# Retention chunk: scores in row tiles, state product in column tiles, some work on other engines, and a new order

## The edit

The scores become eight products of 32 rows, head j of each group of four in rows 32j to 32j+31 and in bank j of a four-bank tile, whose banks 2 and 3 are also those of the gate and value projections. The block diagonal q goes away, and with it four copies of 32 rows on ScalarE; one copy takes q and k out. The state product becomes eight products with 32 columns of weights, each one head, in the bank of the attention output; VectorE updates a compact state with whole instructions and ScalarE copies it into the block form. q with its decay moves from VectorE to GpSimd, x1 from VectorE to ScalarE, the slot arithmetic from GpSimd to VectorE. In TensorE's order the output projection of m2 moves ahead of the value projection, and the state term of the output behind the probabilities. The second phase changes in names of semaphores and in one added instruction on the routing counts.

```diff
-        ps_v = psum("ps_v", [P, 512])
-        ps_g = psum("ps_g", [P, 512])
-        ps_s = psum("ps_s", [P, 1024])
+        ps_mix = psum("ps_mix", [P, 2048])
+        ps_g, ps_v = ps_mix[:, 1024:1536], ps_mix[:, 1536:2048]
+        ps_s = ps_mix[:, :].rearrange("p (j c) -> p j c", j=4)
...
 ScalarE, step:
+                m = Chunk(b, c, 3)
+                    act.wait_ge(s["zshift_done"], m.n + 1)
+                    act.activation(x1[:, m.par, :], z[:, m.par, :], ACT.Identity, bias=zshift[:, m.par, :],
+                                   scale=zrstd[:, m.par, :]).then_inc(s["x1_done"], 1)
...
-                    act.activation(k_t[:, m.par], ps_t[:, 2 * P:4 * P].rearrange("p (g t) -> p g t", g=2), ACT.Copy)
-                    for j in range(4):
-                        r = slice(DK * j, DK * j + DK)
-                        o = act.activation(q_diag[r, m.par, :, j, :],
-                                           ps_t[r, 0:2 * P].rearrange("p (g t) -> p g t", g=2), ACT.Copy)
-                    o.then_inc(s["t_out"], 1)
+                    act.activation(qk_t[:, m.par].rearrange("p i t -> p (i t)"), ps_t[:, :], ACT.Copy)\
+                       .then_inc(s["t_out"], 1)
...
+                m = Chunk(b, c)
+                if m.live and m.c < NC - 1:
+                    act.wait_ge(s["state_c_done"], m.b * (NC - 1) + m.c + 1)
+                    need(act, s["o_done"], m.n)
+                    for j in range(4):
+                        r = slice(DK * j, DK * j + DK)
+                        o = act.activation(state[r, 1 - m.par, :, DV * j:DV * j + DV], state_c[r, 1 - m.par, :, :], ACT.Copy)
+                    o.then_inc(s["state_done"], 1)
 TensorE, step (order before: qk, logits, state term, probs x v, v, t, gate, y, scores, counts, state product, n, x1 turned;
 after: qk, logits, probs x v, state term, y, v, t, gate, scores, counts, state product, n, x1 turned):
                     pe.wait_ge(s["t_out"], m0.n + 1)
-                    need(pe, s["probs_done"], m0.n)
+                    pe.wait_ge(s["v_out"], m0.n + 1)
+                    pe.wait_ge(s["gate_done"], m0.n + 1)
                     for g in range(2):
-                        o = pe.matmul(ps_s[:, 512 * g:512 * g + 512], k_t[:, m0.par, g, :],
-                                      q_diag[:, m0.par, g].rearrange("p j t -> p (j t)"), start=True, stop=True)
+                        for j in range(4):
+                            r = slice(DK * j, DK * j + DK)
+                            o = pe.matmul(ps_s[:, j, P * g:P * g + P], qk_t[r, m0.par, 2 + g, :], qk_t[r, m0.par, g, :],
+                                          start=True, stop=True)
...
                     pe.wait_ge(s["kfade_done"], m0.b * (NC - 1) + m0.c + 1)
                     pe.wait_ge(s["v_out"], m0.n + 1)
+                    if m1.live:
+                        pe.wait_ge(s["normed_done"], m1.n + 1)
                     for g in range(2):
-                        vg = v_pad[:, m0.par].rearrange("p (a two) (f c) -> p a (two f) c", two=2, c=DV)
-                        vg = vg[:, 2 * g:2 * g + 2, ::3, :]
-                        o = pe.matmul(ps_v[:, 256 * g:256 * g + 256], k_fade[:, m0.par, P * g:P * g + P],
-                                      vg, start=True, stop=True)
+                        for j in range(4):
+                            h = 4 * g + j
+                            o = pe.matmul(ps_o[DK * j:DK * j + DK, DV * g:DV * g + DV],
+                                          k_fade[:, m0.par, DK * h:DK * h + DK],
+                                          v_pad[:, m0.par, h, DV * (h % 2):DV * (h % 2) + DV], start=True, stop=True)
...
 VectorE, step:
-                    dve.tensor_tensor(q_fade[:, m0.par].rearrange("p g t -> p (g t)"), ps_t[:, 0:2 * P],
-                                      fade_q[:, :, :].rearrange("p g t -> p (g t)"), ALU.mult)\
...
-                    for j in range(4):
-                        r, col = slice(DK * j, DK * j + DK), slice(DV * j, DV * j + DV)
...
-                            for g in range(2):
-                                o = dve.scalar_tensor_tensor(new[r, g, col], old[r, g, col], fade_c[r, g:g + 1],
-                                                             part[:, g, :], ALU.mult, ALU.add)
+                        for g in range(2):
+                            o = dve.scalar_tensor_tensor(new[:, g, :], old[:, g, :], fade_c[:, g:g + 1], part[:, g, :],
+                                                         ALU.mult, ALU.add)
 GpSimd, step:
+                    pool.tensor_tensor(q_fade[:, m0.par], qk_t[:, m0.par, 0:2, :], fade_q[:, :, :], ALU.mult)\
+                        .then_inc(s["qfade_done"], 1)
```

More of the change, by code:

```diff
@@ L118, in moe_layer @@
         expert_in = sem("expert_in")
+        act_held, dve_held, pool_held = (sem(f"{x}_held") for x in ("act", "dve", "pool"))
         ident = const[:, 0:128]
@@ L191, in phase_one @@
         zrstd = sb("zrstd", [P, 2, 1])
+        zshift = sb("zshift", [P, 2, 1])
         x1 = sb("x1", [P, 2, D])
@@ L196, in phase_one @@
         besti = sb("besti", [P, 8], U32)
-        pick = sb("pick", [P, 2, 4])
+        limit = sb("limit", [P, TOPK * E])
         hot = sb("hot", [P, TOPK * E], BF16)
         place = sb("place", [P, TOPK * E])
-        over = sb("over", [P, 2])
-        sbase = sb("sbase", [P, 2])
-        splace = sb("splace", [P, 2])
+        over = sb("over", [P, TOPK * E])
         slot_f = sb("slot_f", [P, 2])
@@ L346, in step @@
                     need(act, s["s_done"], m.n - 1)
-                    act.activation(k_t[:, m.par], ps_t[:, 2 * P:4 * P].rearrange("p (g t) -> p g t", g=2), ACT.Copy)
-                    for j in range(4):
-                        r = slice(DK * j, DK * j + DK)
-                        o = act.activation(q_diag[r, m.par, :, j, :],
-                                           ps_t[r, 0:2 * P].rearrange("p (g t) -> p g t", g=2), ACT.Copy)
-                    o.then_inc(s["t_out"], 1)
+                    need(act, s["qfade_done"], m.b * (NC - 1) + max(m.c - 2, 0))
+                    act.activation(qk_t[:, m.par].rearrange("p i t -> p (i t)"), ps_t[:, :], ACT.Copy)\
+                       .then_inc(s["t_out"], 1)
                     act.wait_ge(s["g_done"], m.n + 1)
                     need(act, s["gated_done"], m.n - 1)
-                    act.activation(gate[:, m.par, :], ps_g[:, :], ACT.Silu).then_inc(s["gate_done"], 1)
+                    act.activation(gate[:, m.par, :], ps_g, ACT.Silu).then_inc(s["gate_done"], 1)
                     if isinstance(m.n, int) and m.n == 0:
@@ L414, in step @@
                     need(pe, s["normed_done"], m1.n)
+                    need(pe, s["state_c_done"], m1.b * (NC - 1) + min(m1.c + 1, NC - 1))
                     pe.wait_ge(s["probs_done"], m1.n + 1)
                     pe.wait_ge(s["v_out"], m1.n + 1)
-                    if m1.c > 0:
-                        pe.wait_ge(s["qfade_done"], m1.n + 1)
-                        pe.wait_ge(s["state_done"], m1.b * (NC - 1) + m1.c)
-                        for g in range(2):
-                            pe.matmul(ps_o[:, 256 * g:256 * g + 256], q_fade[:, m1.par, g, :], state[:, m1.par, g, :],
-                                      start=g == 0, stop=False, skip_group_check=True)
                     for h in range(NH):
@@ L425, in step @@
                         o = pe.matmul(ps_o[:, P * pair:P * pair + P], probs[:, m1.par, h, :], v_pad[:, m1.par, h, :],
-                                      start=(m1.c == 0 and h == 0), stop=(h == NH - 1), skip_group_check=True)
-                    o.then_inc(s["o_done"], 1)
[L428 to L448, removed]
+                                      start=h == 0, stop=(m1.c == 0 and h == NH - 1), skip_group_check=True)
+                    if m1.c > 0:
+                        pe.wait_ge(s["qfade_done"], m1.b * (NC - 1) + m1.c)
+                        pe.wait_ge(s["state_done"], m1.b * (NC - 1) + m1.c)
+                        for g in range(2):
+                            o = pe.matmul(ps_o[:, 256 * g:256 * g + 256], q_fade[:, m1.par, g, :], state[:, m1.par, g, :],
+                                          start=False, stop=g == 1, skip_group_check=True)
+                    o.then_inc(s["o_done"], 1)
                 if m2.live:
@@ L458, in step @@
                 if m0.live:
+                    need(pe, s["probs_done"], m0.n)
+                    need(pe, s["v_out"], m0.n)
+                    weights_ready(m0, 1)
+                    if isinstance(m0.n, int) and m0.n == 0:
+                        for k in ("const_in", "gw_in"):
+                            pe.wait_ge(s[k], 16)
+                        pe.wait_ge(s["small_set"], 3)
+                        pe.wait_ge(s["fixed"], 1)
+                    project(ps_v, m0, 2 * D).then_inc(s["v_done"], 1)
+                    pe.wait_ge(s["qk_sum"], m0.n + 1)
+                    need(pe, s["glo_done"], m0.n - 1)
+                    need(pe, s["t_out"], m0.n)
```

(166 more changed lines are left out.)

76 lines of the change are left out of this document (27 added, 49 removed).

## What the kernel has to compute

```python
qkv = hidden_states @ w_qkv.T
q, k = _xpos(q, k)                                   # rotary form
retention = jnp.einsum('bhtd,bhsd->bhts', q, k) * scale * dm[None]   # dm: decay**(t-s), causal
out = jnp.einsum('bhts,bhsv->bhtv', retention, v)
normed = (x - mu) / jnp.sqrt(var + EPS)              # per head
gate = jax.nn.silu(hidden_states @ w_gated.T)
y = gate * normed @ w_proj.T
x = _layernorm(x + y)                                # x1
...
logits = xf @ gate_w.T                               # top 2 experts, each with 1024 slots
h = relu(einsum('ecd,ehd->ech', de, fc1_w) + fc1_b); eo = einsum('ech,ehd->ecd', h, fc2_w) + fc2_b
x = _layernorm(x + gates-weighted sum of eo)
```

## Baseline

| what | value |
|---|---|
| time, median of 3 runs | 890.09 us (888.46 to 890.58) |
| the profiled execution's own time | 886.42 us |
| its span in the profile | 884.6 us |
| busy, TensorE / VectorE / GpSimd / ScalarE | 783.6 / 592.6 / 578.7 / 328.7 us |
| first phase, TensorE idle at its end | 0 to 425 us, then to about 470 us |
| granted clock of TensorE, whole span | 0.951 of 2.4 GHz |

### Profiler output for the unedited kernel

One profiled execution on the slowest core, in us unless ns is written; L12 is line 12 of the kernel. 1 busy time (PEld: TensorE's weight loads), 2 busy tenths in 40 slices (PEclk: granted clock), 3 DMA queues, 4 the chain that ended last, 5 costly groups with the idle time before them and its releaser, 6 DMA issues. The chain is left out here.

```text
span 884.6 us, 15831 instructions
## 1 busy us (share of the span) xinstructions
PE 783.6 (89%) x4738; PEld 670.0 (76%) x4738; DVE 592.6 (67%) x1470; ACT 328.7 (37%) x703; POOL 578.7 (65%) x839
## 2 busy tenths in 40 slices
PE   3999999999999999997305999999999999999970
PEld 2778788777878788786204899999999999999860
DVE  6678878787887878787223857575756666664461
ACT  3533434333433433332021434243434333434392
POOL 4536676777677676866612676776767676767676
PEclk9999999999999999999556999999999999999985
DMA  8313111111111111110014142535242524323642
GB/s 245 103 47 121 48 49 43 30 48 48 48 39 32 48 48 34 33 37 25 25 56 143 40 128 48 137 47 134 45 138 45 142 43 141 48 42 49 219 189 86
DMA packets 46930, 67.88 MB, mean 77 GB/s; under 512 B 7710, under 2 KB 38174, under 8 KB 44704
## 3 DMA queue, kind: packets, MB, share of 16 engines
q1 hardware_dynamic: 32928, 49.40, 16.4%
q0 software_dynamic: 13952, 17.88, 11.4%
HBM read 45.05 MB, written 22.23 MB: 76 GB/s over the span
## 5 line engine op out<-in xcount | busy, mean ns | idle before, releaser
L930 ACT ACTIVATE hidden<-ps_h,b_all 128x512 f32<-128x512 f32 x128 | 88.0, 687 | 182.0 <-PE ps_h L981 153.4
L979 PE MATMUL ps_out<-w_hi,h_hi 128*128 128x256 f32 x512 | 145.1, 283 | 1.2 <-DVE h_lo L1066 1.2
L981 PE MATMUL ps_out<-w_hi,h_lo 128*128 128x256 f32 x512 | 145.4, 284 | 0.0
L980 PE MATMUL ps_out<-w_lo,h_hi 128*128 128x256 f32 x512 | 145.3, 284 | 0.0
L1212 POOL DMA_INDIRECT acc_rows<-rows_out,acc_at_u x56 | 94.8, 1693 | 46.1 <-POOL rows_out L1209 39.7
L1064 DVE CAST h_hi<-hidden 128x512 fp32r<-128x512 f32 x112 | 54.7, 488 | 104.3 <-ACT hidden L930 103.8
L1066 DVE TENSOR_TENSOR h_lo<-hidden,h_hi 128x512 fp32r<-128x512 f32 x128 | 92.0, 719 | 28.1 <-ACT hidden L930 24.2
L979 PE MATMUL ps_h<-xg_hi,w_hi 128*128 128x512 f32 x256 | 104.0, 406 | 5.1 <-ACT hidden L930 4.4
L1209 POOL TENSOR_SCALAR rows_out<-rows_out,share_u 128x256 f32<-128x256 f32 x56 | 85.9, 1534 | 30.8 <-DVE rows_out L1171 30.8
L979 PEld LDWEIGHTS ps_out<-w_hi,h_hi 128*128 128x128 f32 x512 | 98.1, 192 | 7.5 <-DVE h_lo L1066 2.2
L980 PE MATMUL ps_h<-xg_lo,w_hi 128*128 128x512 f32 x256 | 102.2, 399 | 0.0
(11 more groups left out here) (181 smaller groups left out, 1905.6 us busy)
## 6 DMA issues: line engine op xcount, KB each, us to landing
landing<-in_w1T SPq DMA_DIRECT2D x8, 1024.0 KB, 4.8
landing<-in_w SPq DMA_DIRECT2D x8, 1024.0 KB, 7.6
xt_raw<-in_xT SPq DMA_DIRECT2D x32, 128.0 KB, 2.5
x_tok<-in_xk SPq DMA_DIRECT2D x32, 128.0 KB, 2.2
acc_rows<-x SPq DMA_DIRECT2D x32, 128.0 KB, 1.7
x_rows<-x SPq DMA_DIRECT2D x32, 128.0 KB, 1.8
acc_all<-acc_rows SPq DMA_DIRECT2D x8, 512.0 KB, 7.8
out<-acc_all SPq DMA_DIRECT2D x8, 512.0 KB, 2.6
```

The lines of the kernel that those rows point to most:

```text
L930: act.activation(hidden[:, k % 2, :], ps_h[k % 2][:, :], ACT.Relu, bias=bias).then_inc(s["relu_done"], 1)
L979: pe.matmul(out_, a_hi, b_hi, start=first, stop=False, skip_group_check=True)
L980: pe.matmul(out_, a_hi, b_lo, start=False, stop=False, skip_group_check=True)
L981: return pe.matmul(out_, a_lo, b_hi, start=False, stop=last, skip_group_check=True)
```

## Timing with the edit

Slower: a run takes 1.4% more time than it did.

| | before | changed |
|---|---|---|
| time, median | 889.28 us (4 runs) | 901.12 us (4 runs, 899.07 to 905.37) |
| profiled execution, its span | 886.42, 884.6 us | 899.07, 896.9 us |
| TensorE busy, 100 to 340 us | 235.45 us | 211.23 us |
| granted clock, whole span | 0.951 | 0.939 |

The ratio is 1.0145, with a 95% interval of 1.011 to 1.018: the changed kernel is slower by about 1.5%. Of the 12.3 us between the two spans, 8.6 lie between the first and the last scores (383.09 and 391.73 us for 31 chunks), 1.6 before them, 1.7 between the last scores and the first expert product; the rest of the expert phase differs by 0.3.

The account below looks back on a forecast made before the run. TensorE was taken to bound the kernel; -1.15 - 0.4 - 0.2 + 0.9 = -0.85 us per chunk, over 32 chunks -27 us, shaded to -24, gave 866 us, range 842 to 889.

Parts of the forecast that it names:

- TensorE bounds the stage: Between 100 and 340 us TensorE is busy 235.45 of 240 us; cheaper VectorE, ScalarE and GpSimd work gains nothing by itself.
- The scores in row tiles overlap: TensorE's score products, four using different array rows, fall from 1.71 to 0.55 us, a gain of 1.15 per chunk.
- The state product in column tiles: TensorE's state product falls from 0.97 to 0.45 us in three chunks of four, a gain of 0.4 on average.
- The scores now wait for the gate's Silu on ScalarE: On TensorE after the gate projection: a 0.6 us Silu wait, with hand-overs some 0.9 us more per chunk.
- About 0.2 us of waits per chunk goes with the new order.: In TensorE's new order, about 0.2 us of waits per chunk was to disappear.
- A shade of 3 us: Over 32 chunks, the -27 us gain was shaded to -24 for VectorE's chain, then nearly as long as the chunk.
- The clock, which the prediction took as full: TensorE's busy time of 235.45 of 240 us, between 100 and 340 us, was read at full clock.
- The way to slower that was named: Small TensorE products run one after another: scores keep 1.71 us, 0.9 us wait stays, about 915 us; slower had chance 0.17.

## Looking back

### Why the prediction was wrong

The main cause of the slowdown is the place of the routing counts in VectorE's order. The change put them behind the masked scores (the scores times the decay), 1.23 us long, and TensorE's transposes of x1 wait for the counts. From the head transposes to those of x1 TensorE took 0.45 us per chunk before and 1.38 us after. With the counts alone put ahead of the masked scores again the changed kernel took 874.9 us instead of 901.1; with the counts alone put behind them (and behind 0.7 us of statistics) in the old kernel, that took 918.5 us instead of about 888.

Point by point:

- TensorE bounds the stage, and work saved on the other engines gains nothing by itself. The trace is in line with it, though no run took work off the others alone: VectorE fell from 194 to 173 us of 240, and the kernel got longer. But "bounds" was read as the sum of TensorE's work. TensorE has one order, and a wait in it costs what work does.
- The scores in row tiles overlap, 0.55 us instead of 1.71. Measured: 0.66. The Trainium skill, "TensorEngine Tiling (Array Packing)", section "Key Properties", says different tiles run in parallel, and the trace agrees: 0.66 us for the eight products against 1.72 us for the whole-array form.
- The state product in column tiles takes 0.45 us instead of 0.97. Measured: 0.36. Mechanism and size were right, but in the changed kernel the saving is worth nothing: with that product done three times over, the kernel took 899.9 us and not more than the 901.1 without, since the counts come no sooner.
- The scores now wait for the gate's Silu on ScalarE, 0.9 us per chunk. Measured: 0.94 (from the start of the gate projection to the scores 2.41 us, before 1.47 to the next product). This was right too. How much of it could be had back is open: letting six of the eight score products go ahead of the wait gave only 2.6 us with the counts put first, and the two products left behind it, which use the same rows of the array and the same bank, take 0.64 us alone.
- "About 0.2 us of waits per chunk goes with the new order." This is the step that failed. Waits did go, some 0.27 us between the counting products and the state product, but 0.93 us came between the head transposes and those of x1. The prediction followed the moves in TensorE's order and counted VectorE's work; it did not follow the order in which VectorE gives TensorE what it waits for. The code of the change as a whole has the counts behind the masked scores, and in the trace of the kernel before those take 1.23 us.
- A shade of 3 us was given for VectorE's chain, as nearly as long as the chunk. The loss lay with VectorE, 26 us, but by the order of its work and not by its length: it was busy for 173 of 240 us.
- The clock, which the prediction took as full, fell to its lower level in three chunks of the changed kernel's steady stretch, each 1.2 to 1.5 us longer: some 4.2 us of the 12.3 us between the profiled spans. With the counts first no such chunk is left in that stretch, and with the counts put last in the old kernel two such chunks appear where it had none; so the falls go with the same wait.
- The way to slower that was named, products one after another, did not come about. The slower side was reached by another way.

Without the failed step the sum was near: 866 us forecast, 874.9 us with the counts first. There the chunk falls by 0.50 us instead of 0.85. The trace has 0.16 us more in the output projection, 0.18 around the logits, values and state term and 0.13 in the transposes of heads and x1, against 0.13 less in the value projection and the turning of q and k; no run took these apart.

### What to carry to other kernels

Where engines run fixed orders and wait on each other, a new order has to be read as a table of hand-overs: for each wait of the bounding engine, what its producer now does first. A small operation of 0.2 us that the bounding engine waits for belongs ahead of a 1.2 us operation for which there is still time. In this kernel that order alone was worth 26 us of 901. A saving just ahead of such a wait is worth nothing until the wait is gone.

### What the runs showed of the hardware

- Eight float32 products of 32 rows, in four groups of rows (row tiles) and four banks, held TensorE for 0.66 us, where two whole-array products with as many columns held it for 1.72: 2.6 times as fast. Two of them that use the same rows and the same bank held it for 0.64 us alone, so the gain comes with different rows and banks; no run separates these two. Eight products of 32 columns with 64 columns moving held it for 0.36 us, and 24 of them for 0.80.
- Right after the two waits of a chunk, 0.78 us for the gate and 0.69 us for the counts, TensorE's granted clock read 0.55 over a stretch of 3.8 us, which is mostly its lower level, 1.2 GHz, and 1.00 again behind it. In the changed kernel this came in two of the 20 chunks and in the one before them. In the old kernel with the counts put last it came in two of 20, right after the wait for the counts alone, 1.5 us. With the gate's wait alone (counts first) it came in none. Most chunks with the same waits kept the full clock; what decides is not shown.
- The transposes of x1 and the counts touch different columns of one bank, and by the code the wait between them is there for the bank alone. The Trainium skill, "PSUM — Partial Sum Buffer", section "PSUM bank collisions raise a hardware error", has the rule that accesses of two engines are kept apart by bank and group of 32 partitions, or simply by bank, and not by address. No run here shows what happens without the wait.
